# Layer-1 cross attention: weight requests ahead of the key stacks, and the fill of ones behind the first weights

## The chip, the cores and the metric

The kernel runs on one core of one Trainium2 chip. The metric is the device time of one execution in microseconds, as the median of the runs. The core's engines run side by side and meet at semaphores: TensorE (PE, with its weight loads as PEld), VectorE (DVE), ScalarE (ACT), GpSimd (POOL) and SyncE (SP), which here issues DMA transfers. Each engine takes its own instructions in order, so an instruction that waits holds up all behind it on the same engine.

## The reference

The program computes a two-layer perceiver: cross attention, self attention and a feed-forward part, twice, on 256 query rows of width 512 and a context of 4096 rows of width 256. The change touches only the cross attention of layer 1. Cut to it, with the 16 learned rows at the end of the context treated apart:

```python
def _L1_xattn_ref(x, y, ...):                  # H = 16 heads, HD = 32
    kv_dca = (y_dca @ Wkv_dca + bkv_dca).reshape(b, DCA, 2, H, HD)
    q = _ln((x @ Wq + bq).reshape(b, s1, H, HD), qn_w, qn_b)
    kv = jnp.concatenate([y_main @ Wk + bk, y_main @ Wv + bv], axis=-1)
    kv = kv.reshape(b, s2, H, 2 * HD)
    k = _ln(kv[..., :HD], kn_w, kn_b)
    v = kv[..., HD:]
    ctx = _attn(qT, k.transpose(0, 2, 1, 3), v.transpose(0, 2, 1, 3))
    ctx = ctx + DCA_WEIGHT * ctx_dca
    return ctx @ Wo + bo
```

`_ln` is a layer norm over each head's 32 numbers, `_attn` a softmax attention with scale 32 ** -0.5.

## The kernel before, in words

`cross1_attention` treats the 16 heads in 4 groups of 4 heads (`NG`, `HG`), because 4 heads of 32 numbers fill 128 partitions. For each group it goes through the context in 8 chunks (`NCH`) of 512 rows. Chunks are counted through, n = 0 to 31, so group g begins at chunk 8g. Every engine runs its own loop over steps; step n makes the keys and values of chunk n, turns the keys of chunk n-1, finds the greatest scores of chunk n-2 and computes scores, exponentials and values of chunk n-4.

**Weights of a group.** `load_weights(g)` on SP issues two transfers, L1410 for `w_raw` (128x512 numbers, 256 KB, keys' and values' weights) and L1412 for `bk_raw` (the key bias), both counted in `w_loaded`. `w_raw` exists once. VectorE makes from it, in 11 parts (`prepare_weights`), the centred weights split into a high and a low part, `w_hi` and `w_lo`, which exist twice. Part 0 is L1728, the mean over each head, part 2 is L1732, a scaling of that mean, the last part is L1749, and behind it VectorE raises `w_ready`. Group 0's parts stand together ahead of the loop. Those of group g+1 are spread over the loop of group g by `PREPARED_AT`: parts 0 and 1 in step 8g+1 behind the maxima 5 and 7, the rest in the three steps that follow. TensorE's key products L1502 of a group's first chunk wait for `w_ready`.

**Keys.** ScalarE squares a chunk's raw keys (L1656), VectorE sums the squares (L1763), ScalarE makes the reciprocal root, VectorE applies it (L1768), TensorE turns the keys (L1512), ScalarE writes them as `k_hi` (L1631) and `k_lo` (L1635), and GpSimd subtracts one from the other (L1468).

**Stacks.** The score product needs the keys' high, low and high part below each other on 96 partitions. SP puts them there with 12 transfers a chunk, L1431 for `k_hi` and L1436 for `k_lo`, 64 KB each, into `stacks`, once `khi_done` and `klo_done` say that the keys are made. Rows 96 and 97 of `stacks` hold ones; GpSimd fills them once, L1452, before its loop. Only the scores L1553 read them, from step 4 on. The queries' stack is made by 12 transfers as well, L1421.

**Maxima and shifts.** VectorE reads TensorE's scores eight times a step for the greatest value (L1776). After every second chunk it splits the shifts (L1792 to L1798), and TensorE turns them (L1532) before it goes on.

SP's order is written out by hand: weights of group 0, the queries' 12 transfers, then per chunk its 12 stack transfers, and behind those of chunks 0, 8 and 16 the next group's weights.

```python
                if n % NCH == 0 and n // NCH + 1 < NG:
                    sp.wait_ge(w_ready, n // NCH + 1)
                    load_weights(n // NCH + 1)
```

Of the kernel before, what the change touches and what calls it, by code (L numbers as in the profile page):

```python
# [31 lines left out]
NCH = KV // CH  # L32
# [1091 lines left out]
NG = H // HG  # L1124
# [189 lines left out]
def cross1_attention(nc, T, c, probs, qT, q_high, own, attnT, ctxT_hi, ctxT_lo, load_next):  # L1314
# [18 lines left out]
    with ExitStack() as ctx:  # L1333
# [28 lines left out]
        def ring_bank(*unit):  # L1362
            return RING + order.place[unit][0]

        w_loaded, const_loaded, prepared, w_ready, bias_rows_ready, chain_w = map(
            t.sem, ("w_loaded", "const_loaded", "prepared", "w_ready", "bias_rows_ready", "chain_w"))
# [41 lines left out]
        def _(sp):  # L1408
# [8 lines left out]
            for j in range(HG):  # L1417
                heads = queries[:].rearrange("p (g j) s -> p j g s", j=HG)[:, j].bitcast(F32)
                rows = slice(j * HD, (j + 1) * HD)
                for place, part in enumerate((q_high, q_high, qT)):  # L1420
                    sp.dma_start(heads[place * HD:(place + 1) * HD], part[rows]).then_inc(q_landed, 16)  # L1421
            for n in range(N):
                sp.wait_ge(khi_done, n + 1)
                at_least(sp, s_done, 8 * (n - STACKS + 1))
                for a in range(2):
                    if a == 1:
                        sp.wait_ge(klo_done, n + 1)
                    for j in (2 * a, 2 * a + 1):
                        rows = slice(j * HD, (j + 1) * HD)
                        for place in (0, 2):  # L1430
                            sp.dma_start(stacks[place * HD:(place + 1) * HD, n % STACKS, j].bitcast(F32),  # L1431
                                         k_hi[rows, n % 2, :]).then_inc(k_landed[a][n % 2], 16)
                    if a == 0:
                        sp.wait_ge(klo_done, n + 1)
                    for j in (2 * a, 2 * a + 1):
                        sp.dma_start(stacks[HD:2 * HD, n % STACKS, j].bitcast(F32),  # L1436
                                     k_lo[j * HD:(j + 1) * HD, n % 2, :]).then_inc(k_landed[a][n % 2], 16)
                if n % NCH == 0 and n // NCH + 1 < NG:
                    sp.wait_ge(w_ready, n // NCH + 1)
                    load_weights(n // NCH + 1)  # L1440
            sp.wait_ge(kv_done, N)
            load_next(sp)

# [1 line left out]
        def _(pool):  # L1445
# [3 lines left out]
            pool.wait_ge(bias_rows_ready, 3)  # L1449
            nc.gpsimd.memset(row_kinds[0:1, 0:1], 1.0).then_inc(bias_rows_ready, 1)  # L1450
            nc.gpsimd.memset(row_kinds[0:1, 1:2], 0.0).then_inc(bias_rows_ready, 1)
            nc.gpsimd.memset(stacks[STACK:SHIFTED, :, :, :].bitcast(F32), 1.0).then_inc(prepared, 1)  # L1452
            pool.wait_ge(prepared, 1)

# [1109 lines left out]
```

## Time and profile before

| | us |
|---|---|
| median of 3 runs | 1966.64 |
| lowest and highest run | 1965.25, 1971.64 |
| profiled execution | 1965.12 |
| its span in the trace | 1963.4 |
| TensorE busy | 1723.4 (88%) |
| ScalarE busy | 1114.1 (57%) |
| VectorE busy | 1102.2 (56%) |
| GpSimd busy | 285.6 (15%) |

The profile is of one execution, and its times count from the start of its span. The mean granted TensorE clock over the span was 0.917 of full speed. Busy time of an engine is the sum of its instructions; idle time is put down to the event that came last before the waiting instruction started.

### The profile page before, as it was taken

How to read it: one execution, taken by the hardware profiler on the slowest of the kernel's cores; microseconds unless marked ns; L12 is line 12 of the kernel's file. 1: busy time of each engine (PE TensorE's matmuls, PEld its weight loads, DVE VectorE, ACT ScalarE, POOL GpSimd, SP SyncE). 2: the span in 40 equal slices, each digit the busy share in tenths (PEclk: the TensorE clock that was granted, in tenths of full speed). 3: DMA queues.
4: the chain of work that ended last, by engine and by line, in shares of the span. 5: the costliest groups of instructions: out<-in, count | busy, mean ns of one | idle time of the engine just before them, and what ended most of it. 6: DMA issues, size and time to landing. Idle time of an engine off the chain costs nothing. (4 is left out here: it accounts for less than half of the span.)

```text
span 1963.4 us, 32379 instructions
## 1 busy us (share of the span) xinstructions
PE 1723.4 (88%) x10530; PEld 1338.9 (68%) x10530; DVE 1102.2 (56%) x2642; ACT 1114.1 (57%) x2300; POOL 285.6 (15%) x203
## 2 busy tenths in 40 slices
PE   7689999999999999999989997659898999885554
PEld 6478888888888888888847654347676777542322
DVE  3456665555556555566413313447576767438966
ACT  5467777777777777777613201026565666517622
POOL 2000000000000000000000000024445554501900
PEclk9799999999999999999999988669999999985567
DMA  7000000000000000000241320032222222630000
GB/s 270 3 6 7 3 5 5 5 3 5 5 5 3 5 5 5 3 5 4 73 172 69 108 97 23 31 74 71 61 66 66 67 70 66 226 113 1 1 1 11
DMA packets 53762, 89.41 MB, mean 46 GB/s; under 512 B 9489, under 2 KB 19225, under 8 KB 52514
## 3 DMA queue, kind: packets, MB, share of 16 engines
q1 hardware_dynamic: 53666, 88.17, 14.4%
q8 instruction: 55, 0.90, 0.2%
q14 instruction: 41, 0.34, 0.1%
HBM read 60.88 MB, written 0.52 MB: 31 GB/s over the span
## 5 line engine op out<-in xcount | busy, mean ns | idle before, releaser
L488 PE MATMUL cross_pc_ps<-layer_ctx_hl,cross_pt_hi 128*128 128x512 f32 x1024 | 371.3, 402 | 1.9 <-DVE cross_pt_lo L640 1.8
L640 DVE TENSOR_TENSOR cross_pt_lo<-cross_t_ps,cross_pt_hi 128x512 fp32r<-128x512 f32 x256 | 165.6, 687 | 333.2 <-ACT cross_pt_hi L583 333.2
L490 PE MATMUL cross_pc_ps<-layer_ctx_hl,cross_pt_lo 128*128 128x256 f32 x1024 | 286.9, 280 | 0.0
L488 PEld LDWEIGHTS cross_pc_ps<-layer_ctx_hl,cross_pt_hi 128*128 128x128 f32 x1024 | 192.4, 188 | 47.8 <-ACT cross_pt_hi L583 2.5
L1776 DVE TENSOR_REDUCE cross_chunk_max<-cross_ps 128x1 f32<-128x512 f32 (+1 forms) x256 | 171.8, 685 | 85.5 <-PE cross_ps L1523 83.9
L490 PEld LDWEIGHTS cross_pc_ps<-layer_ctx_hl,cross_pt_lo 128*128 128x128 f32 x1024 | 193.3, 189 | 3.7
L1649 ACT ACTIVATE layer1cross_probs<-cross_ps 128x512 f32<-128x512 f32 x256 | 145.4, 596 | 86.5 <-PE cross_ps L1553 80.1
L571 ACT ACTIVATE cross_probs<-cross_probs,cross_negmax 128x512 f32<-128x512 f32 x256 | 183.7, 732 | 2.3 <-DVE cross_negmax L662 2.3
L651 DVE CUSTOM_DVE_ANT_0 cross_probs<-cross_s_ps,cross_rrms 128x512 f32<-128x512 f32 x256 | 166.0, 684 | 17.2 <-ACT cross_rrms L563 9.3
L550 ACT ACTIVATE cross_sq_hi<-cross_k_ps 128x512 fp32r<-128x512 f32 x128 | 76.6, 599 | 169.9 <-PE cross_k_ps L447 169.9
L1460 POOL TENSOR_TENSOR cross_halves<-layer1cross_probs 128x512 f32<-128x512 f32 x120 | 152.8, 1301 | 11.0 <-ACT layer1cross_probs L1649 11.0
L843 POOL MEMSET self0a_mask<- 128x384 f32 x1 | 0.4, 417 | 988.7 <-POOLq L98 988.7
L583 ACT ACTIVATE cross_pt_hi<-cross_t_ps 128x512 fp32r<-128x512 f32 x256 | 137.8, 586 | 10.8 <-PE cross_t_ps L476 10.7
L476 PE MATMUL cross_t_ps<-keep_ident,cross_probs 128*128 128x128 f32 x1024 | 134.3, 273 | 0.0
L476 PEld LDWEIGHTS cross_t_ps<-keep_ident,cross_probs 128*128 128x128 f32 x1024 | 119.8, 141 | 17.9 <-ACT cross_probs L571 1.7
L560 ACT ACTIVATE cross_rrms<-cross_ms_ps,keep_eps 128x512 f32<-128x512 f32 x128 | 88.5, 692 | 65.6 <-PE cross_ms_ps L456 65.6
L466 PE MATMUL cross_s_ps<-cross_k_hi,cross_q_hi 128*128 128x512 f32 x256 | 113.5, 443 | 0.0
L625 DVE TENSOR_TENSOR cross_sq_lo<-cross_squares,cross_sq_hi 128x512 fp32r<-128x512 f32 x128 | 88.4, 691 | 37.0 <-ACT cross_squares L552 36.3
L1523 PE MATMUL cross_ps<-cross_stacks,cross_queries 96*128 96x512 f32 (+1 forms) x256 | 105.9, 434 | 3.3 <-DMA cross_stacks<-cross_k_lo 1.7
L445 PE MATMUL cross_k_ps<-context_ctxT_hi,cross_wk_hi 128*128 128x512 f32 x256 | 101.6, 397 | 4.9 <-DVE cross_wk_lo L612 4.9
L1553 PE MATMUL cross_ps<-cross_queries,cross_stacks 98*128 98x256 f32 x512 | 102.2, 292 | 2.3 <-ACT layer1cross_probs L1649 2.3
L467 PE MATMUL cross_s_ps<-cross_k_lo,cross_q_hi 128*128 128x512 f32 x256 | 103.5, 404 | 0.0
(362 smaller groups left out, 3629.4 us busy)
## 6 DMA issues: line engine op xcount, KB each, us to landing
cross_stacks<-cross_k_hi SPq DMA_DIRECT2D x256, 64.0 KB, 2.0
cross_stacks<-cross_k_lo SPq DMA_DIRECT2D x128, 64.0 KB, 2.0
queries_wq<-in_wq SPq DMA_DIRECT2D x4, 1024.0 KB, 8.7
queries_raw<-in_ctxT SPq DMA_DIRECT2D x4, 1024.0 KB, 7.9
queries_raw<-in_ctx SPq DMA_DIRECT2D x4, 1024.0 KB, 5.6
layer_rows_w<-in_wo SPq DMA_DIRECT2D x4, 1024.0 KB, 7.7
layer_wide_w<-in_wq_s SPq DMA_DIRECT2D x4, 1024.0 KB, 13.0
layer_rows_w<-in_wo_s SPq DMA_DIRECT2D x1, 4096.0 KB
```

Source lines behind the costliest of these rows:

```text
L466: nc.tensor.matmul(s_ps[:, q, :], q_hi[:, rows], k_hi[:], start=True, stop=False)
L476: last = nc.tensor.transpose(t_ps[:, q, j * P:(j + 1) * P], probs[:, q, at:at + P], c["ident"][:])
L488: nc.tensor.matmul(pc_ps[:, q, :], pt_hi[:, q, cols], ctx_hl[:, tile, :], start=(tile == 0), stop=False)
L490: last = nc.tensor.matmul(pc_ps[:, q, 0:CD], pt_lo[:, q, cols], ctx_hl[:, tile, 0:CD], start=False, stop=(tile == NT - 1))
L571: nc.scalar.activation(probs[:, q, cols], probs[:, q, cols], ACT.Exp, bias=negmax[:, q:q + 1], accum_out=chunk_sum[:, q, ch:ch + 1]).then_ ...
L583: nc.scalar.activation(pt_hi[:, q, :], t_ps[:, q, :], ACT.Copy).then_inc(pthi_done, 1)
L640: nc.vector.tensor_tensor(pt_lo[:, q, :], t_ps[:, q, :], pt_hi[:, q, :].bitcast(F32), ALU.subtract).then_inc(ptlo_done, 1)
L651: nc.vector.tensor_tensor_reduce(out=probs[:, q, ch * CH:(ch + 1) * CH], in0=s_ps[:, q, :], in1=rrms[:], scale=1.0, scalar=LOWEST, op0=ALU ...
L1460: nc.gpsimd.tensor_tensor(halves[:, (4 * m + 2 * half + pair) % SUMS, :], probs[:, first % SLOTS, :], probs[:, (first + 2) % SLOTS, :], AL ...
L1523: nc.tensor.matmul(ps[:, ring_bank("max", p, k), 0:width(p)], queries[0:STACK, HG * (p // NCH) + j, q * P:(q + 1) * P], stacks[0:STACK, p ...
L1649: nc.scalar.activation(probs[:, n % SLOTS, :], ps[:, SCORE + n % 2, :], ACT.Exp, scale=SCALE1).then_inc(exp_done, 1)
L1776: nc.vector.tensor_reduce(chunk_max[:, k, p % SPAN:p % SPAN + 1], ps[:, ring_bank("max", p, k), 0:width(p)], AX_X, ALU.max)\
```

## The change

In SP's loop the test, the wait and the two requests for the next group's weights move from behind the chunk's 12 stack transfers to ahead of them, and so also ahead of the waits for that chunk's keys. On GpSimd one wait is added: the fill of rows 96 and 97 with ones waits until `w_ready` is 1. No instruction with work in it is added or removed.

```diff
             for n in range(N):
+                if n % NCH == 0 and n // NCH + 1 < NG:
+                    sp.wait_ge(w_ready, n // NCH + 1)
+                    load_weights(n // NCH + 1)
                 sp.wait_ge(khi_done, n + 1)
                 at_least(sp, s_done, 8 * (n - STACKS + 1))
...
-                if n % NCH == 0 and n // NCH + 1 < NG:
-                    sp.wait_ge(w_ready, n // NCH + 1)
-                    load_weights(n // NCH + 1)
             sp.wait_ge(kv_done, N)
             load_next(sp)
...
             nc.gpsimd.memset(row_kinds[0:1, 1:2], 0.0).then_inc(bias_rows_ready, 1)
+            pool.wait_ge(w_ready, 1)
             nc.gpsimd.memset(stacks[STACK:SHIFTED, :, :, :].bitcast(F32), 1.0).then_inc(prepared, 1)
```

On SP, at the start of the stage, the order was this: group 0's weights, a constant, the queries, chunk 0's stacks, group 1's weights, chunk 1's stacks.

```order
L1410 DMA cross_w_raw<-in_wkv 128x512
L1412 DMA cross_bk_raw<-in_bk 2x128
L1415 DMA cross_affine<-in_affine_k 128x2
L1421 DMA cross_queries<-layer1cross_probs 32x4x256 x12
L1431 DMA cross_stacks<-cross_k_hi 32x512 x4
L1436 DMA cross_stacks<-cross_k_lo 32x512 x2
L1431 DMA cross_stacks<-cross_k_hi 32x512 x4
L1436 DMA cross_stacks<-cross_k_lo 32x512 x2
L1410 DMA cross_w_raw<-in_wkv 128x512
L1412 DMA cross_bk_raw<-in_bk 2x128
```

The same place on SP in the changed program, where lines behind the moved block have other numbers (L1431 is L1434, L1436 is L1439):

```order
L1410 DMA cross_w_raw<-in_wkv 128x512
L1412 DMA cross_bk_raw<-in_bk 2x128
L1415 DMA cross_affine<-in_affine_k 128x2
L1421 DMA cross_queries<-layer1cross_probs 32x4x256 x12
L1410 DMA cross_w_raw<-in_wkv 128x512
L1412 DMA cross_bk_raw<-in_bk 2x128
L1434 DMA cross_stacks<-cross_k_hi 32x512 x4
L1439 DMA cross_stacks<-cross_k_lo 32x512 x2
L1434 DMA cross_stacks<-cross_k_hi 32x512 x4
L1439 DMA cross_stacks<-cross_k_lo 32x512 x2
```

Group 1's two requests moved from behind chunk 0's twelve transfers to directly behind the queries'. At chunks 8 and 16 the same pair moves over the same twelve transfers.

On GpSimd, before its loop, with the waits printed; semaphores are reused through the program and shown by the name of their first use:

```order
L1446 MEMSET cross_bk_rows 128x256
L1447 MEMSET cross_row_kinds 2x1
L1448 MEMSET cross_row_kinds 2x1
L1450 MEMSET cross_row_kinds 1x1 [waits queries0_low_by_dve]
L1451 MEMSET cross_row_kinds 1x1
L1452 MEMSET cross_stacks 2x8192
L1468 TENSOR_TENSOR cross_k_lo<-cross_k_lo,cross_k_hi 128x512 [waits queries0_logvar_done,cross1_prepared]
```

The same place on GpSimd in the changed program, where `queries0_low_by_pool` is the printed name of `w_ready`:

```order
L1446 MEMSET cross_bk_rows 128x256
L1447 MEMSET cross_row_kinds 2x1
L1448 MEMSET cross_row_kinds 2x1
L1450 MEMSET cross_row_kinds 1x1 [waits queries0_low_by_dve]
L1451 MEMSET cross_row_kinds 1x1
L1453 MEMSET cross_stacks 2x8192 [waits queries0_low_by_pool]
L1469 TENSOR_TENSOR cross_k_lo<-cross_k_lo,cross_k_hi 128x512 [waits queries0_logvar_done,cross1_prepared]
```

The fill keeps its place among GpSimd's instructions and gets a wait in front of it.

## Rows read from the trace of the kernel before

**Rows 1.** The page's slices, granted TensorE clock in tenths, 40 equal slices:

```profile
PEclk9799999999999999999999988669999999985567
```

**Rows 2.** Waits from 1270 to 1730: us in total, times, longest us:

```profile
DVE cross_w_mean L1728 <- DMA cross_bk_raw<-in_bk: 26.3, 4, 12.4
PE cross_ps L1532 <- DVE cross_shift_parts L1798: 17.0, 13, 5.7
```

**Rows 3.** Timeline, stage's start: start, length, engine, line, tiles, count, [idle before <-releaser]:

```profile
1275.34 6.92 POOL L1452 MEMSET cross_stacks<- 2x8192 f32 x1
1276.78 0.42 DVE L1728 TENSOR_REDUCE cross_w_mean<-cross_w_raw 128x8 f32<-128x256 f32 x1 [0.46 <-DMA cross_bk_raw<-in_bk]
...
1277.54 4.75 DVE L1732 TENSOR_SCALAR cross_w_mean<-cross_w_mean 128x8 f32<-128x8 f32 x1
...
1285.81 0.58 PE L1502 MATMUL cross_ps<-cross_w_hi,context_ctxT_hi 128*128 128x256 f32 x1 [9.63 <-DVEq L1753]
...
1292.34 0.69 DVE L1763 TENSOR_REDUCE cross_var_sum<-cross_work 128x16 f32<-128x512 f32 x1 [6.64 <-ACT cross_work L1656]
...
1297.11 1.28 POOL L1468 TENSOR_TENSOR cross_k_lo<-cross_k_lo,cross_k_hi 128x512 f32<-128x512 f32 x1 [14.85 <-ACT cross_k_lo L1635]
```

**Rows 4.** One tile, `w_mean`: executions, ns min/median/max, first and last start:

```profile
L1732 DVE TENSOR_SCALAR cross_w_mean<-cross_w_mean x4: 161/162/4755, 1277.5 to 1515.7; 128x8 f32<-128x8 f32 x4
```

**Rows 5.** Timeline of SP's DMA issues, 1272 to 1310:

```profile
1276.35 7.87 SPq L1421 DMA_DIRECT2D cross_queries<-layer1cross_probs  x12
...
1303.89 0.58 SPq L1410 DMA_DIRECT2D cross_w_raw<-in_wkv  x1
```

**Rows 6.** Timeline, filling of the pipeline, ScalarE, VectorE and TensorE:

```profile
1299.89 0.60 ACT L1656 ACTIVATE cross_work<-cross_ps 128x512 f32<-128x512 f32 x1 [2.94 <-PE cross_ps L1504]
...
1306.78 0.42 DVE L1728 TENSOR_REDUCE cross_w_mean<-cross_w_raw 128x8 f32<-128x256 f32 x1 [12.44 <-DMA cross_bk_raw<-in_bk]
...
1307.43 0.66 DVE L1763 TENSOR_REDUCE cross_var_sum<-cross_work 128x16 f32<-128x512 f32 x1
...
1310.16 1.08 PE L1512 MATMUL cross_ps<-keep_ident,cross_work 128*128 128x128 f32 x4 [7.88 <-DVE cross_chunk_max L1776]
...
1321.08 0.63 PE L1512 MATMUL cross_ps<-keep_ident,cross_work 128*128 128x128 f32 x4 [2.55 <-DVE cross_chunk_max L1776]
```

**Rows 7.** Windows: length, busy us of PE, PEld, DVE, ACT, POOL, clock, DMA:

```profile
1310.10:1314.90 4.80, 4.74 (x19) 4.47 (x20) 2.09 (x5) 1.45 (x2) 1.28 (x1) 0.50 0.17 41
1322.00:1324.00 2.00, 2.00 (x10) 1.87 (x8) 1.03 (x3) 1.20 (x2) 0.72 (x1) 0.50 0.12 30
```

**Rows 8.** Timeline around the stall of step 9, SP, VectorE and TensorE:

```profile
1387.77 2.19 SPq L1436 DMA_DIRECT2D cross_stacks<-cross_k_lo  x2
...
1403.07 0.42 DVE L1728 TENSOR_REDUCE cross_w_mean<-cross_w_raw 128x8 f32<-128x256 f32 x1 [6.61 <-DMA cross_bk_raw<-in_bk]
...
1405.58 1.87 PE L1532 MATMUL cross_ps<-keep_ident,cross_shift_parts 128*2 128x128 f32 x8 [5.54 <-DVE cross_shift_parts L1798]
```

**Rows 9.** Timeline, ScalarE's key copies of chunks 8, 9, 16, 17, 24, 25:

```profile
1391.92 0.78 ACT L1631 ACTIVATE cross_k_hi<-cross_ps,cross_affine 128x512 fp32r<-128x512 f32 x1
...
1411.80 0.79 ACT L1631 ACTIVATE cross_k_hi<-cross_ps,cross_affine 128x512 fp32r<-128x512 f32 x1
...
1494.84 0.78 ACT L1631 ACTIVATE cross_k_hi<-cross_ps,cross_affine 128x512 fp32r<-128x512 f32 x1
...
1514.64 0.78 ACT L1631 ACTIVATE cross_k_hi<-cross_ps,cross_affine 128x512 fp32r<-128x512 f32 x1
...
1597.70 0.78 ACT L1631 ACTIVATE cross_k_hi<-cross_ps,cross_affine 128x512 fp32r<-128x512 f32 x1
...
1610.06 0.78 ACT L1631 ACTIVATE cross_k_hi<-cross_ps,cross_affine 128x512 fp32r<-128x512 f32 x1
```

**Rows 10.** Timeline of step 25, VectorE's shifts and TensorE's transposes of them:

```profile
1605.00 1.00 DVE L1798 TENSOR_TENSOR cross_shift_parts<-cross_shift,cross_shift_parts 128x8 f32<-128x8 f32 x1
...
1606.06 1.03 PE L1532 MATMUL cross_ps<-keep_ident,cross_shift_parts 128*2 128x128 f32 x8 [0.25 <-DVE cross_shift_parts L1798]
```

## The prediction

> **What bounds the kernel now.** I read first the page's slices, which give the stage its place: layer 1's cross attention runs from about 1274 to 1720 us of the 1963.4 us span, and the granted TensorE clock, 9 in its other slices, is 6 tenths in the slice of its start (the 27th of 40, 49 us each) [rows 1]. Then the waits between 1270 and 1730 us. Two lines matter there [rows 2]. VectorE stood 26.3 us in four waits in front of `cross_w_mean`, the first step of preparing a group's weights, for the load of the bias row (issued right behind the weights). TensorE stood 17.0 us in front of the shift transposes L1532, the longest 5.7 us; a wait of 7.88 us in front of the key transposes L1512 shows in the timeline [rows 6]. The long ones are what this change aims at. Between them TensorE is the bound: outside the fill of the pipeline and the two stalls it idles a few tenths of a microsecond a step, so time taken off its stalls is time off the stage, and what follows the stage is released by the stage's end.
>
> **Part 1: the fill of ones on GpSimd.** In the program before, GpSimd's fill runs from 1275.34 for 6.92 us, to 1282.26. VectorE's L1732, a multiplication of 128x8 numbers, starts at 1277.54 and takes 4.75 us, ending at 1282.29, when the fill does [rows 3]. The same line takes 0.16 us in its other executions (minimum 161, median 162 ns of four) [rows 4]. So it was held up by the fill, and that costs 4.75 - 0.16 = 4.6 us. All of it is on the path: TensorE's first key product L1502 starts at 1285.81, when VectorE's queue reports the weights ready, and has nothing else in hand. After the change the fill waits for that preparation: it would run from about 1281.2 to 1288.2. What hides it there: GpSimd's next work is the subtraction of keys, at 1297.11 before, so at about 1292.5, 4.3 us after the fill's end; its ones are read first by the scores, far later. VectorE's next work is L1763, at 1292.34 before, so at 1287.7, under the last half microsecond of the fill. That is a reduction, and the reduction L1728 at 1276.78 ran beside the fill in 0.42 us, as long as the one at 1306.78 without it [rows 3, 6]. If L1763 were held all the same it would cost 0.5 us. The gain is 4.6 us, with bounds 4.1 and 4.8.
>
> The Trainium skill, page "SBUF — State Buffer", section "Who interferes with whom", says that a one-input VectorE instruction in a two-port mode and any GpSimd instruction exclude each other for their whole length, and that a reduction never takes part. L1732 against L1728 agrees with it. The same section says that a VectorE instruction with two SBUF inputs contends with a GpSimd instruction that reads SBUF; by that rule the last step of splitting the shifts (L1798, two SBUF inputs) is held once the stall of part 2b is gone, and this case's trace has such a row, which I use below.
>
> **Part 2a: the second group's weights, in the fill of the pipeline.** Before, SP issues them from 1303.89 on, behind all twelve stack transfers of chunk 0 and 1, and VectorE, which has come to the preparation in its fixed order, waits 12.44 us until 1306.78 [rows 5, 6]. Behind that wait stands the variance of chunk 1, L1763, at 1307.43, although ScalarE had its squares ready at 1299.89 + 0.60 = 1300.49 [rows 6]. After the change the two requests stand behind the twelve transfers of the queries, whose issue ends at 1276.35 + 7.87 = 1284.22 [rows 5]; `w_ready` is up by 1281.2, so SP does not wait for it. From issue to VectorE's start was 1306.78 - 1303.89 = 2.9 us, so they land by about 1287.1, perhaps a microsecond later behind the queries' backlog. VectorE asks for them when it has normed chunk 0, at 1306.78 - 12.44 = 1294.34 before, so at 1289.7. Covered, by 1.6 to 2.6 us. L1763 then starts with its squares: 1307.43 - 1300.5 = 6.9 us earlier relative to the work in front. What is late next: TensorE's key transposes L1512, at 1310.16 before with 7.88 us of idle time in front, wait for VectorE's first maxima, which follow VectorE's norming, and that moves by the same 6.9 us. The first score products, whose stacks come by DMA, ended at 1310.16 - 7.88 = 1302.28, ahead of the new place of these maxima, so they leave the 6.9 whole. SP's stack transfers of chunk 0 need keys that are made after L1763 at 1287.7 at the earliest, 3.5 us behind the queries' last issue, and two requests take SP 1.2 us at most (0.58 for the weights [rows 5]), so they delay nothing.
>
> The clock adds a term with two ends. Before, TensorE restarted at 1310.16 at half clock, 0.50 from 1310.1 to 1314.9 [rows 7]. After, it would have 1310.16 - 6.9 - 1299.9 = 3.4 us between chunk 1's key products and this restart, with the two score products among them. The nearest row is the gap of 2.55 us in front of 1321.08 [rows 6], behind which the clock was 0.50 from 1322 to 1324 [rows 7]. By it the clock falls again and nothing is gained; I take 0. The other end is no fall: 4.8 us at half clock would then take 2.4, a gain of 2.4 us. Where the clock rises again at three other restarts can also shift by one or two microseconds, worth about 1 us either way.
>
> **Part 2b: the third and fourth group's weights.** For chunk 8 the requests stood behind that chunk's twelve transfers. VectorE waited 6.61 us until 1403.07, the splitting of the shifts stood behind, and TensorE waited 5.54 us in front of L1532 [rows 8]. After the change they go out when chunk 7's transfers are issued, at 1387.77 + 2.19 = 1389.96 in the old frame. With the 2.9 us from above they land at 1392.9; VectorE asks at 1403.07 - 6.61 = 1396.46. Covered by 3.6 us. Chunk 8's keys are ready at 1391.92 + 0.78 = 1392.7 [rows 9], and SP has issued the two requests (1.2 us at most) by 1391.2, so no stack transfer moves.
>
> The gain isn't the idle time alone, since TensorE came back at half clock. The cleanest price is a whole step against its twin: from ScalarE's key copy of chunk 8 to that of chunk 9 it is 1411.80 - 1391.92 = 19.88 us, for chunks 16 and 17 1514.64 - 1494.84 = 19.80, and for chunks 24 and 25, the same place in the last group, where no weights follow, 1610.06 - 1597.70 = 12.36 [rows 9]. That is 7.5 and 7.4 us. The twin has no weight preparation, though: two small VectorE steps, 0.42 us and one on 2x128 numbers. The first falls in a pause of VectorE; the second could delay the shifts by 0.2 us or so. But in the twin L1798 takes 1.00 us and ends with a GpSimd sum, and TensorE waited 0.25 us for it [rows 10]; a later start under the same sum ends at the same time. So the stall doesn't vanish wholly, its last quarter of a microsecond stays, and the twin already holds it. Sum for the two: 14.9 us, lower bound 14.3.
>
> **Sum.** 4.6 + 6.9 + 14.9 = 26.4 us, from 23.5 (every part at its lower end, a clock that rises later) to 30. The profiled execution took 1965.12 us, so 1938.7; the median of the three runs, 1966.64, gives 1940.2. The median lies 1.5 us above the profiled run with one run of the three at 1971.64; I take the middle, 1939.5 us.
>
> **Rivals.** (A) The stall changes its name: in steps 9 and 17 VectorE with the two added steps becomes late for the shifts, and TensorE waits 2 us or more in front of L1532 in each. For it: the steps with first preparation never ran without the stall. Against: in the steps that hold the other parts of the preparation nothing lengthens. Price: 4 to 7 us given back, 1943.5 to 1946.5.
>
> (B) Clock: TensorE's restart in the fill finds the full clock, which gives 2.4 us more and up to 2 elsewhere: 1935 to 1937. For it: the idle time shrinks from 7.88 to about 1 us in one piece. Against: rows 6 and the fall behind 2.55 us.
>
> (C) The load for group 1 lands late behind the queries' transfers. From 1289.7 on each microsecond costs one; a delay of 3 us would leave 1.4 us lost, 7 would lose 5: 1941 to 1945.
>
> (D) It doesn't do what it says: the waits of VectorE move away but TensorE's stalls were set by something else that came at the same time. Then only the 4.6 us remain, 1935 + 27 = 1962. Against: in both stalls every step between the landing and TensorE's restart follows at once.
>
> (E) Slower: SP's requests for weights in front of the stacks hold these up. It decides if SP still has the requests in hand when the keys of the chunk are made; then each of the three loads delays twelve transfers by at most the 2.9 us from its request to its use, 3 x 2.9 = 8.7 us, and if the gains above were hidden as well it would end at 1975. The point is 1392.7 against 1391.2 at chunk 8, 1.5 us of slack, and the stacks are wanted a whole step later, so I give it little.
>
> **How the numbers follow.** Forecast as worked out, 0.62; A 0.12; B 0.13; C 0.05; D 0.05; E with its like 0.03. The range takes in the forecast, B, C and most of A: 1934 to 1946.5. A measurement of this kernel tells about 0.3% (5.9 us) from no change; all but D and E are beyond it: faster 0.93, same 0.05, slower 0.02.
>
> **What would show it.** L1732's maximum falls to about 0.16 us, and the fill stands at 1281 to 1288 with L1763 unhindered. The waits of `cross_w_mean` for a load fall from 26.3 us to about 0.5, the one at the stage's start. L1512's wait of 7.9 falls to about 1, L1532's long ones to about 0.3. The key copies of chunks 0 and 1 stand 6.9 us closer together, those of 8 and 9 and of 16 and 17 about 12.4. The other steps keep their length. I am wrong if one of the 12.4 comes out above 14, or if a new wait of TensorE for stack transfers appears.

## The result and the profile after

The changed kernel takes 1944.45 us (median of 4 runs, 1941.45 to 1945.74) against 1967.95 us for the kernel before (4 runs, 1965.25 to 1971.64). The ratio is 0.9878, with a 95% interval from 0.9863 to 0.9894: 24.0 us less, between 20.9 and 27.0. The forecast was 1939.5 us, with a range from 1934.0 to 1946.5, so the time lies inside it and 5 us above its middle. A second series of the same program gave 1939.87 us (4 runs, 1939.83 to 1946.25) and a ratio of 0.9864 (0.9845 to 0.9883). The two medians of one program are 4.6 us apart, and the time goes with the clock: in the second series the granted clock over the span was 0.922 to 0.923 in the three runs at 1939.8 to 1939.9 us and 0.919 in the run at 1946.25.

The profiled execution took 1943.73 us. Its page, first line and granted clock by slices (the first 15 us of the stage lie mostly in the 27th slice, whose digit is 6 before and after: half clock is still granted there; the eight digits behind it are 9 in both):

```profile
span 1942.0 us, 32379 instructions
...
PEclk9799999999999999999998989769999999985567
```

The stage's start, from the timeline (start, length, engine, line, operation, tiles, count, idle before and its releaser). It answers to [rows 3]; lines behind the moved block have numbers one to three higher:

```profile
1279.45 0.42 DVE L1729 TENSOR_REDUCE cross_w_mean<-cross_w_raw 128x8 f32<-128x256 f32 x1 [0.61 <-DMA cross_bk_raw<-in_bk]
...
1280.21 0.17 DVE L1733 TENSOR_SCALAR cross_w_mean<-cross_w_mean 128x8 f32<-128x8 f32 x1
...
1283.90 6.92 POOL L1453 MEMSET cross_stacks<- 2x8192 f32 x1 [6.09 <-DVEq L1754]
...
1283.90 0.58 PE L1503 MATMUL cross_ps<-cross_w_hi,context_ctxT_hi 128*128 128x256 f32 x1 [5.20 <-DVEq L1754]
...
1290.81 0.69 DVE L1764 TENSOR_REDUCE cross_var_sum<-cross_work 128x16 f32<-128x512 f32 x1 [7.01 <-ACT cross_work L1657]
...
1292.72 0.41 DVE L1729 TENSOR_REDUCE cross_w_mean<-cross_w_raw 128x8 f32<-128x256 f32 x1
```

The scaling takes 0.17 us in place of 4.75, the fill runs beside TensorE's first key products, and the reduction in its last stretch (L1764, 1290.81, the fill ends at 1290.82) takes its usual 0.69 us. The second `w_mean`, which waited 12.44 us for its load in [rows 6], follows VectorE's norming with no wait.

SP's issues, to compare with [rows 5] and [rows 8]:

```profile
1278.87 7.85 SPq L1421 DMA_DIRECT2D cross_queries<-layer1cross_probs  x12
1286.76 0.59 SPq L1410 DMA_DIRECT2D cross_w_raw<-in_wkv  x1
1287.40 0.30 SPq L1412 DMA_DIRECT2D cross_bk_raw<-in_bk  x1
1294.36 2.47 SPq L1434 DMA_DIRECT2D cross_stacks<-cross_k_hi  x4
...
1382.55 0.59 SPq L1410 DMA_DIRECT2D cross_w_raw<-in_wkv  x1
1383.18 0.31 SPq L1412 DMA_DIRECT2D cross_bk_raw<-in_bk  x1
1385.68 2.41 SPq L1434 DMA_DIRECT2D cross_stacks<-cross_k_hi  x4
```

Both pairs of requests are out well ahead of the stack transfers behind them: SP is idle 6.7 us after the first pair and 2.2 us after the second.

The end of step 9 answers to [rows 8] and to the twin in [rows 10]:

```profile
1389.32 0.41 DVE L1729 TENSOR_REDUCE cross_w_mean<-cross_w_raw 128x8 f32<-128x256 f32 x1
...
1392.17 1.01 DVE L1799 TENSOR_TENSOR cross_shift_parts<-cross_shift,cross_shift_parts 128x8 f32<-128x8 f32 x1
...
1393.23 1.03 PE L1533 MATMUL cross_ps<-keep_ident,cross_shift_parts 128*2 128x128 f32 x8 [0.25 <-DVE cross_shift_parts L1799]
```

TensorE's wait fell from 5.54 to 0.25 us, and its transposes take 1.03 us in place of 1.87, at full clock. The line before it shows where the last quarter of a microsecond comes from: L1799 takes 1.01 us, as in the twin.

TensorE's restart in the fill answers to the 7.88 us wait in [rows 6] and to [rows 7]. The line is from the timeline, the windows give length, busy us of PE, PEld, DVE, ACT, POOL, clock, DMA share and GB/s:

```profile
1301.69 0.63 PE L1513 MATMUL cross_ps<-keep_ident,cross_work 128*128 128x128 f32 x4 [1.37 <-DVE cross_chunk_max L1777]
```

```profile
1301.70:1303.70 2.00, 1.81 (x11) 1.44 (x12) 1.21 (x3) 1.34 (x2) 0.00 (x0) 1.00 0.27 66
1303.90:1307.20 3.30, 3.30 (x15) 3.11 (x14) 1.54 (x3) 0.00 (x0) 1.25 (x1) 0.50 0.40 99
```

The wait fell from 7.88 to 1.37 us. The restart found the full clock (four transposes in 0.63 us, 1.08 before), and half clock came 2 us later.

Steps of the stage in each trace, worked out from the starts of ScalarE's key copies ([rows 9], L1632 after). "Start to first key" is from the stage's first TensorE instruction (L1486) to the first key product, the stage ends with the first product of the output projection (L717):

| us | before | after | gain |
|---|---|---|---|
| start to first key product | 11.57 | 7.13 | 4.44 |
| first key product to key copy 0 | 9.70 | 9.66 | 0.04 |
| key copy 0 to 1 | 15.77 | 8.80 | 6.97 |
| 1 to 2 | 10.47 | 10.82 | -0.35 |
| 2 to 3 | 11.17 | 12.68 | -1.51 |
| 8 to 9 | 19.88 | 12.36 | 7.52 |
| 16 to 17 | 19.80 | 12.35 | 7.45 |
| all other steps together (26) | 309.06 | 309.08 | -0.02 |
| key copy 31 to the output | 42.12 | 42.46 | -0.34 |
| stage | 449.54 | 425.34 | 24.20 |

The stage gained 24.2 us, the span 1963.4 - 1942.0 = 21.4. The other 2.8 us are lost in code that the change leaves alone, 2.5 of them before the stage begins (its first instruction is at 1276.77, before it was at 1274.24).

### The profile page after: what moved, and what is told of

Same layout as the page of the kernel before. It is cut to its first block and busy times, and to the rows that moved or that the text cites. A ratio compares the mean times of both kernels' runs of the same rounds, so it can differ in the third digit from the quotient of the medians.

```text
span 1942.0 us, 32379 instructions
## 1 busy us (share of the span) xinstructions
PE 1722.9 (89%) x10530; PEld 1340.0 (69%) x10530; DVE 1100.7 (57%) x2642; ACT 1113.1 (57%) x2300; POOL 285.6 (15%) x203
```

## The experiments

Every kernel below was measured beside the kernel before on the same chip; the experiments fell on three chips. "Early loads alone", "group 1's load late" and "loads half way" are the changed kernel with one thing put back or moved, the rows with extra products are the changed kernel with products added, the other experiments are the kernel before with one thing changed. There is one trace of the kernel before, and all gains in the stage are counted from it. The stages were taken apart in the same way:

| us | start to first key | to key copy 0 | 0 to 1 | 1 to 2 | 2 to 3 | 8 to 9 | 16 to 17 | 31 to output | stage |
|---|---|---|---|---|---|---|---|---|---|
| before | 11.57 | 9.70 | 15.77 | 10.47 | 11.17 | 19.88 | 19.80 | 42.12 | 449.54 |
| after | 7.13 | 9.66 | 8.80 | 10.82 | 12.68 | 12.36 | 12.35 | 42.46 | 425.34 |
| after, second series | 7.05 | 8.21 | 8.16 | 10.41 | 11.18 | 12.37 | 12.36 | 43.35 | 422.18 |
| fill's wait alone | 7.12 | 9.66 | 15.92 | 10.89 | 11.31 | 19.97 | 19.89 | 42.22 | 446.07 |
| the same, second series | 7.15 | 9.65 | 15.82 | 10.91 | 11.33 | 20.01 | 19.94 | 42.18 | 446.05 |
| early loads alone | 11.57 | 9.71 | 8.42 | 9.77 | 11.66 | 12.36 | 12.36 | 43.82 | 428.79 |
| group 1's load late | 7.06 | 9.65 | 15.73 | 11.01 | 11.38 | 12.37 | 12.36 | 43.62 | 432.27 |
| loads half way | 6.95 | 8.36 | 8.84 | 10.34 | 10.98 | 13.98 | 14.02 | 46.04 | 428.62 |
| fill in four pieces | 9.77 | 9.02 | 15.75 | 10.38 | 11.16 | 19.54 | 19.52 | 41.95 | 446.34 |
| scalings with two tensors | 7.07 | 9.66 | 15.78 | 10.96 | 11.36 | 20.12 | 19.79 | 42.22 | 446.00 |
| extra products in the fill | 6.97 | 6.91 | 8.41 | 9.65 | 9.92 | 12.36 | 12.37 | 40.86 | 416.55 |
| and at the end | 7.17 | 6.93 | 8.41 | 9.65 | 10.41 | 12.37 | 12.37 | 40.72 | 417.20 |

### The fill's wait alone

```diff
--- kernel before
+            pool.wait_ge(w_ready, 1)
             nc.gpsimd.memset(stacks[STACK:SHIFTED, :, :, :].bitcast(F32), 1.0).then_inc(prepared, 1)
```

> The kernel before with only GpSimd's new wait: the fill of ones stands behind the first weights, the loads stay where they were. My theory (the fill held VectorE's L1732 and nothing else): L1732's maximum is 0.16-0.17 us in place of 4.75, the first key product comes 4.4 us sooner behind the stage's start (11.6 to 7.2 us), both 6.6 us waits and the 12.4 us wait for loads stay, the stage is 4.4 us shorter (449.6 to about 445.2), the time about 4.4 us under before, ratio 0.998. Rival (the time was given back in the fill of the pipeline, because the second group's weights then wait for SP all the same): the first key product comes sooner, but the key copy of chunk 1 does not, and the stage keeps 449 to 450 us.

Measured: 1960.51 us (5 runs) against 1967.3 (8 runs), ratio 0.9956 (0.9941 to 0.9972), where the stage was 3.47 us shorter. The stage agrees with the theory: the first key product comes 4.45 us sooner, 1 us of it is given back in small pieces from there on (0.15 to 0.4 us in the first steps, 0.1 us in each of the two stalls), and the waits for loads are all there. The time is lower than the stage explains, so the same kernel was measured again.

> The kernel with the fill's wait alone once more, because its median lay 6.8 us under that of before where its stage was 3.5 us shorter. My theory (4.4 us on the path, the rest runs of before that lie high): stage 444.5 to 446.5 us, ratio 0.9965 to 0.9985. Rival (the fill alone is worth more than the trace of the stage shows): ratio under 0.9960 again.

Measured: 1961.7 us (6 runs) against 1968.59 (10 runs), ratio 0.9969 (0.9957 to 0.9982), stage 446.05 us. The stage's 3.5 us would be a ratio of 0.9982, at the edge of the second interval and outside the first. The second interval is 3.5 to 8.5 us, the first 5.5 to 11.6; the traces show 3.5 in the stage, and what the rest is was not found. The traced executions don't stand for the medians: that of before took 1965.12 us, 2.2 and 3.5 us under the two medians of before, and the first one here 1963.38, the slowest of its five runs, so that the two differ by only 1.7 us. The ten runs of before in the second series lie between 1965.0 and 1970.74 us, with a granted clock from 0.917 to 0.915. The timeline of the second trace:

```profile
1277.00 0.42 DVE L1729 TENSOR_REDUCE cross_w_mean<-cross_w_raw 128x8 f32<-128x256 f32 x1 [0.61 <-DMA cross_bk_raw<-in_bk]
...
1277.76 0.17 DVE L1733 TENSOR_SCALAR cross_w_mean<-cross_w_mean 128x8 f32<-128x8 f32 x1
...
1302.42 0.42 DVE L1729 TENSOR_REDUCE cross_w_mean<-cross_w_raw 128x8 f32<-128x256 f32 x1 [12.07 <-DMA cross_bk_raw<-in_bk]
...
1305.80 1.09 PE L1513 MATMUL cross_ps<-keep_ident,cross_work 128*128 128x128 f32 x4 [7.91 <-DVE cross_chunk_max L1777]
```

The hold on the scaling is gone, and the wait for group 1's weights with TensorE's 7.91 us behind it is as it was in [rows 6]. The two parts of the change touch different waits.

### The early loads alone

```diff
--- changed kernel
-            pool.wait_ge(w_ready, 1)
             nc.gpsimd.memset(stacks[STACK:SHIFTED, :, :, :].bitcast(F32), 1.0).then_inc(prepared, 1)
```

> The changed kernel with GpSimd's wait taken out again: the fill stands in its old place, the loads are early. My theory (the parts add up): L1732 takes 4.75 us again, the waits for loads other than the first are gone, the key copies of chunks 0 and 1 are 8.8 us apart, those of 8 and 9 and of 16 and 17 12.36; the stage takes 449.6 - 7.0 - 7.5 - 7.45 = 427.6 plus or minus 2 for the clock in the fill of the pipeline, the ratio 0.989 to 0.990. Rival (the fill of ones hid part of the gain, since both meet in the same stretch): the stage takes 430 or more. If the clock's longer fall at step 3, which cost 1.5 us in the changed kernel, comes from the loads it is here again; if it is a matter of where in time the restart falls, it may be gone or different.

Measured: 1947.97 us (4 runs), ratio 0.9897 (0.9876 to 0.9918), stage 428.79 us, 20.75 under before. With the 3.47 us of the fill alone that is 24.2, what the whole change gained in the stage. The parts add up, though that they do so to 0.1 us is luck: the stage of one and the same program moves by 3.2 us between its two traces (below). The timeline has the hold again and no wait at the second `w_mean`:

```profile
1275.47 6.92 POOL L1452 MEMSET cross_stacks<- 2x8192 f32 x1
...
1277.77 4.64 DVE L1732 TENSOR_SCALAR cross_w_mean<-cross_w_mean 128x8 f32<-128x8 f32 x1
...
1294.38 0.41 DVE L1728 TENSOR_REDUCE cross_w_mean<-cross_w_raw 128x8 f32<-128x256 f32 x1
```

The step from chunk 2 to 3 takes 11.66 us here, not 12.68, but the long half-clock stretch is here as well: the granted clock was 0.50 from 1311.7 to 1318.4 us, and that of the changed kernel was 0.51 over 7.0 us. It only began earlier in the step. So this run doesn't tell whether the early loads bring it; the second trace of the changed kernel does.

### Group 1's load late, the others early

```diff
--- changed kernel
-                if n % NCH == 0 and n // NCH + 1 < NG:
+                if n > 0 and n % NCH == 0 and n // NCH + 1 < NG:
                     sp.wait_ge(w_ready, n // NCH + 1)
                     load_weights(n // NCH + 1)
...
+                if n == 0:
+                    sp.wait_ge(w_ready, 1)
+                    load_weights(1)
```

> The changed kernel, with only group 1's weights requested where they were before, behind chunk 0's stacks and ahead of chunk 1's. My theory: the wait of VectorE for this load is back at about 12.4 us and the key copies of chunks 0 and 1 are 15.8 us apart, the two later stalls stay away (12.36 each), the stage takes 425.4 + 5.1 to 7.0 = 430.5 to 432.4 us: the lower end if the long half-clock stretch at step 3 is gone, as it was before. Rival (the early loads of groups 2 and 3 are worth less without the first): steps 9 and 17 longer than 13.

Measured: 1950.76 us in one run, stage 432.27 us, inside the stated interval. Chunk 0 to 1 takes 15.73 us again, VectorE waits 11.98 us and TensorE 7.84 us, and steps 9 and 17 stay at 12.4. So 6.93 us of the whole belong to this one request (15.73 against 8.80; against the second trace of the changed kernel, 8.16, it is 7.57):

```profile
1304.94 0.42 DVE L1732 TENSOR_REDUCE cross_w_mean<-cross_w_raw 128x8 f32<-128x256 f32 x1 [11.98 <-DMA cross_bk_raw<-in_bk]
...
1308.32 1.09 PE L1516 MATMUL cross_ps<-keep_ident,cross_work 128*128 128x128 f32 x4 [7.84 <-DVE cross_chunk_max L1780]
```

### The later loads half way

```diff
--- changed kernel
-                if n % NCH == 0 and n // NCH + 1 < NG:
+                if n == 0 and n // NCH + 1 < NG:
...
                 for a in range(2):
+                    if a == 1 and n > 0 and n % NCH == 0 and n // NCH + 1 < NG:
+                        sp.wait_ge(w_ready, n // NCH + 1)
+                        load_weights(n // NCH + 1)
                     if a == 1:
                         sp.wait_ge(klo_done, n + 1)
```

> The changed kernel, with the weights of groups 2 and 3 requested behind the first six of the chunk's twelve stack transfers. The loads should land some 2.7 to 3.0 us behind VectorE's question. My theory (the stall of TensorE is the lateness less 1.1 us of cover, and the clock falls only behind a long enough one): VectorE waits 2.7 to 3.0 us in each, TensorE 1.5 to 2.0 us in front of the shift transposes, the clock does not fall, steps 9 and 17 take 13.9 to 14.4 us. Rival (the cost of lateness is in proportion, 7.5 us for 6.6): 15.3 to 15.8 us. Second rival (VectorE has slack there): 12.4.

Measured: VectorE waited 2.94 us at chunk 8, TensorE 1.87 us, and the two steps took 13.98 and 14.02 us, as the theory had it. From the timeline and, last, the window behind the restart (length, busy us of PE, PEld, DVE, ACT, POOL, clock, DMA share, GB/s):

```profile
1388.69 0.42 DVE L1732 TENSOR_REDUCE cross_w_mean<-cross_w_raw 128x8 f32<-128x256 f32 x1 [2.94 <-DMA cross_bk_raw<-in_bk]
...
1390.98 0.17 DVE L1802 TENSOR_TENSOR cross_shift_parts<-cross_shift,cross_shift_parts 128x8 f32<-128x8 f32 x1
...
1391.20 1.03 PE L1536 MATMUL cross_ps<-keep_ident,cross_shift_parts 128*2 128x128 f32 x8 [1.87 <-DVE cross_shift_parts L1802]
```

```profile
1391.00:1396.00 5.00, 4.63 (x42) 3.36 (x43) 4.05 (x8) 2.94 (x7) 0.00 (x0) 1.00 0.07 16
```

For the kernel before, the window behind the 5.54 us wait was this:

```profile
1405.00:1410.00 5.00, 4.42 (x26) 2.11 (x27) 2.76 (x7) 1.11 (x3) 0.00 (x0) 0.50 0.02 3
```

A wait of 1.87 us costs 1.6 us more than the 0.25 that is always there, and the clock stays full. A wait of 5.54 us costs 7.5: 5.3 of idle time, and by subtraction 2.2 for the half clock behind it. Lateness is not priced in proportion, which is why the whole step of the twin was the right measure and the idle time was not. This holds for these steps, where TensorE had long been at full clock; in the fill half clock also came behind waits of 2.5 us.

### The fill in four pieces, in its old place

```diff
--- kernel before
-            nc.gpsimd.memset(stacks[STACK:SHIFTED, :, :, :].bitcast(F32), 1.0).then_inc(prepared, 1)
-            pool.wait_ge(prepared, 1)
+            for part in range(STACKS):
+                nc.gpsimd.memset(stacks[STACK:SHIFTED, part, :, :].bitcast(F32), 1.0).then_inc(prepared, 1)
+            pool.wait_ge(prepared, STACKS)
...
-                    pe.wait_ge(prepared, 1)
+                    pe.wait_ge(prepared, STACKS)
```

> The kernel before, with the fill of ones in its old place but written as four fills of 2x2048 numbers in place of one of 2x8192. My theory (VectorE's L1732 is held until the one GpSimd instruction that runs ends): each fill takes about 1.75 us, L1732 is held until the end of the one that it meets, 0.2 to 1.9 us, or is let in between two of them and holds the next, so the first key product comes 7.3 to 9 us behind the stage's start in place of 11.6. Rival (GpSimd keeps VectorE out as long as it has fills in its queue): 4.6 us again and 11.6.

Measured: 1961.43 us in one run, with one of before at 1968.50; the stage is 3.2 us shorter, the first key product 9.77 us behind the stage's start, 0.8 above the stated interval and 1.8 under before. The timeline says why:

```profile
1275.06 7.08 POOL L1453 MEMSET cross_stacks<- 2x2048 f32 x4
...
1277.41 1.22 DVE L1733 TENSOR_SCALAR cross_w_mean<-cross_w_mean 128x8 f32<-128x8 f32 x1
1278.66 1.73 DVE L1735 TENSOR_SCALAR cross_b_mean<-cross_b_mean 2x4 f32<-2x4 f32 x1
1280.42 0.43 DVE L1737 TENSOR_TENSOR cross_w_raw<-cross_w_raw,cross_w_mean 128x256 f32<-128x256 f32 x1
```

Four fills in 7.08 us are 1.77 us each, so they end at about 1276.8, 1278.6, 1280.4 and 1282.1 (an estimate from equal lengths). The first scaling is let in at the end of the second fill and ends at 1278.63, the next one, which is ready at once, is held through the whole third fill and ends at 1280.39. VectorE is let in between two fills, then GpSimd goes first again: the hold is per instruction, as the theory had it, but here it fell on both scalings, which stand in a row. I had counted one. The addition behind them, L1737, with two inputs, was not held beside the fourth fill: 0.43 us, against 0.42 where no fill runs.

### Scalings with two tensors, the fill in its old place

```diff
--- kernel before
-                    last = nc.vector.tensor_scalar(w_mean[:], w_mean[:], -1.0 / HD, None, ALU.mult)
+                    last = nc.vector.tensor_tensor(w_mean[:], w_mean[:], minus_share[:], ALU.mult)
...
-                    last = nc.vector.tensor_scalar(b_mean[:], b_mean[:], -1.0 / HD, None, ALU.mult)
+                    last = nc.vector.tensor_tensor(b_mean[:], b_mean[:], minus_share[0:2, 0:HG], ALU.mult)
...
-                    last = nc.vector.tensor_scalar(bk_raw[:], bk_raw[:], of_raw, None, ALU.mult)
+                    last = nc.vector.tensor_tensor(bk_raw[:], bk_raw[:], of_raw.to_broadcast([2, P]), ALU.mult)
...
+            nc.vector.memset(minus_share[:], -1.0 / HD).then_inc(chain_w, 1)
+            dve.wait_ge(chain_w, 1)
             split_queries()
```

`minus_share` is a new tile that holds the constant; VectorE fills it once, at the stage's start.

> The kernel before, fill and loads in their old places, with the three scalings by a constant in VectorE's preparation (L1732, L1734, L1744) written as products of two tensors in SBUF. The Trainium skill (page SBUF — State Buffer, section Who interferes with whom) has such an instruction contend only with a GpSimd instruction that reads SBUF, and a fill reads nothing. By that rule: the scalings take 0.2 to 0.4 us beside the fill, the first key product comes about 7.2 us behind the stage's start, with the fill unmoved. Rival (the fill holds every VectorE instruction that uses two tensors in SBUF too): 4.6 us in the first scaling and 11.6 again.

Measured: 1960.77 us in one run, with one of before at 1968.50, first key product at 7.07 us, stage 446.00:

```profile
1274.45 6.93 POOL L1453 MEMSET cross_stacks<- 2x8192 f32 x1
...
1276.73 0.17 DVE L1733 TENSOR_TENSOR cross_w_mean<-cross_w_mean,cross_minus_share 128x8 f32<-128x8 f32 x1
1276.93 0.15 DVE L1735 TENSOR_TENSOR cross_b_mean<-cross_b_mean,cross_minus_share 2x4 f32<-2x4 f32 x1
```

The same arithmetic in the same place beside the same fill, in another form of instruction, isn't held at all. It gives what moving the fill gives (446.00 against 446.07 and 446.05 us), so the fill cost nothing but this hold. The rule of the Trainium skill (page "SBUF — State Buffer", section "Who interferes with whom"), that an instruction with two SBUF inputs contends only with a GpSimd instruction that reads SBUF, agrees with the 0.17 us here beside a fill, which reads nothing, and with the 1.01 us of L1799 beside a GpSimd sum.

### The changed kernel again

> The changed kernel once more, for a second trace and more runs. My theory (2.2 us of the forecast 26.4 were lost to where TensorE's clock rises and falls, which differs between executions of the same program): the first key product 7.1 us behind the stage's start, steps 9 and 17 at 12.36 again, but the step from chunk 2's to chunk 3's keys, 12.7 us in the first trace, anywhere from 11.0 to 12.7; the stage 423.5 to 427. Rival (the early start itself causes the longer half-clock stretch at that step): 12.7 again. Ratio 0.986 to 0.990.

Measured: 1939.87 us, ratio 0.9864, stage 422.18 us, 3.2 us shorter than in the first trace of the same program. The steps 9 and 17 are the same to 0.01 us. All of the difference lies in the fill and at the stage's end, where TensorE restarts after idle time: 1.45 us up to key copy 0, 0.64, 0.41 and 1.50 us in the three steps behind it, with 0.9 given back at the end. Between the first two key copies the mean granted clock was 0.81 in the first trace and 1.00 in the second. The windows of the step from chunk 2 to 3, first trace, then second:

```profile
1314.00:1321.00 7.00, 6.82 (x27) 6.21 (x27) 3.90 (x8) 0.63 (x1) 1.27 (x1) 0.51 0.36 89
```

```profile
1310.00:1313.50 3.50, 3.50 (x15) 3.20 (x15) 1.57 (x3) 1.45 (x2) 1.27 (x1) 0.52 0.19 47
```

TensorE was at half clock for 7.0 us in the one and for 3.5 us in the other, behind the same last wait (2.54 and 2.55 us in front of the key transposes). In the step before, where the clock was the same (a mean of 0.84 in both), the times still differ by the 0.41 us; that isn't explained. The rival, that the early start itself brings the long stretch, falls.

### Extra products where TensorE waits

```diff
--- changed kernel
+            def keep_busy(count):
+                for i in range(count):
+                    nc.tensor.matmul(ps[:, SCORE + i % 2, :], ctxT_hi[:, 0, 0:P], ctxT_hi[:, 0, 0:CH],
+                                     start=True, stop=True)
...
             turn_own()
+            keep_busy(BUSY[0])
             for n in range(STEPS + 1):
                 m, p = n - LAG, n - order.max_lag
+                if 1 <= n <= 3:
+                    keep_busy(BUSY[n])
...
+                if n in (2, 3):
+                    keep_busy(BEFORE_TURN[n - 2])
                 if 0 <= n - 1 < N:
                     turn_keys(n - 1)
```

with `BUSY = (11, 11, 6, 0)` and `BEFORE_TURN = (5, 11)`.

> The changed kernel with 44 extra products of 128x512 on TensorE whose results nobody reads, in banks that are unused until step 4: 11 ahead of the first key product, 11 ahead of step 1, 6 and 5 ahead of step 2's scores and key transposes, 11 ahead of step 3's key transposes. They stand where TensorE waited, and keep it at work. My theory (the half clock of the pipeline's fill is the price of those waits): the clock is full from the first key product to step 4, chunk 0's keys come 2 to 3 us sooner, the step from chunk 2 to 3 takes about 9 to 10 us, the stage 418 to 421 us, ratio 0.984 to 0.986. Rival (the fill is bound by the stack transfers and VectorE, not by TensorE's clock): the clock is full but the stage keeps 424 or more.

Measured: 1939.1 us (5 runs), ratio 0.9842 (0.9828 to 0.9856), stage 416.55 us, 5.6 and 8.8 us under the two traces of the changed kernel. The windows from 1283 to 1318, without the extra products (the first trace; the second has a clock of 0.86) and with them:

```profile
1283.00:1318.00 35.00, 25.68 (x126) 23.02 (x127) 14.76 (x27) 9.17 (x18) 10.73 (x4) 0.74 0.39 92
```

```profile
1283.00:1318.00 35.00, 29.00 (x184) 24.80 (x183) 20.67 (x41) 10.25 (x20) 10.79 (x4) 1.00 0.48 112
```

The clock is full all through the fill of the pipeline, key copy 0 comes 2.75 us sooner, the step from chunk 2 to 3 takes 9.92 us. Not all of the 5.6 and 8.8 us is the fill's: up to key copy 3 the stage gained 7.2 us on the first trace and 3.1 on the second (41.86 us against 49.09 and 45.01), and 1.6 and 2.5 us came in the stretch behind the last key copy, where no product was added and the mean granted clock was 0.95 against 0.92 and 0.88. So the half clock of the fill is worth 3 to 7 us in this stage, depending on the trace it is held against, and it comes from the waits. Step 1 to 2 stays at 9.65 us in both kernels with extra products. TensorE waits 1.44 us for a stack transfer in front of its first score products, between key copies 0 and 1, and 0.85 us for one between 1 and 2: probably the next bound of the fill, which no run here tests.

### And at the stage's end

The last kernel with `keep_busy_late` products of 96 rows by 512 columns in the banks of the keys, which are free by then:

```diff
+                    if n > N and i % 2 == 1:
+                        keep_busy_late(1)
                     if n < N:
                         keys_values(n, (0, 5, 10, 15, 20, 24)[i - 2], (5, 10, 15, 20, 24, 28)[i - 2])
...
                 if 0 <= m - 1 < N:
                     sums(m - 1)
+            keep_busy_late(12)
```

That is 24 products more: one behind each of three score pairs in four steps, and twelve behind the last sums.

> The one with extra products in the fill, and further ones at the stage's end: one of 96 rows by 512 columns behind three of the eight score pairs in each step that makes no keys, and 12 behind the last sums, where TensorE waits 3.8 us for the division. My theory: the stretch from the last key copy to the output product, 42.1 to 46.0 us in the traces so far, takes 40 to 41, the whole 1 to 4 us less than with the products in the fill alone. Rival (TensorE has no slack between the score pairs, so that each extra product delays the next by its 0.2 us): the same or 1 to 3 us more.

Measured: 1934.46 us (4 runs), ratio 0.9826 (0.9811 to 0.9841). This beats both kernels: its interval lies wholly under those of the two series of the changed kernel. But not where I had expected it. The stretch from the last key copy to the output product is 40.72 us against 40.86: nothing, although the mean granted clock rose from 0.95 to 1.00 in it. What gained is the projection that follows. With the fill's products alone, then with those at the end:

```profile
1695.77 7.75 PE L717 MATMUL out_y_ps<-layer1out_wo,layer1out_attnT 128*128 128x512 f32 x14 [3.81 <-PEq L1335]
...
1710.48 1.97 PE L142 MATMUL norm_turned<-keep_ident,norm_xn 128*128 128x128 f32 x8 [3.81 <-DVE norm_xn L123]
```

```profile
1695.50 6.25 PE L717 MATMUL out_y_ps<-layer1out_wo,layer1out_attnT 128*128 128x512 f32 x14 [0.87 <-PEq L1335]
...
1708.79 1.97 PE L142 MATMUL norm_turned<-keep_ident,norm_xn 128*128 128x128 f32 x8 [3.81 <-DVE norm_xn L123]
```

From the projection's start to the next transposes it is 14.7 us against 13.3, 1.4 us less: in its first 3 us the granted clock was 0.50 with the fill's products alone (1695.8 to 1698.8) and 1.00 with those at the end. The spans differ by 4.2 us, of which 0.9 lie ahead of the stage. Between the two series with extra products the intervals overlap, so what the late ones are worth beyond those 1.4 us is not settled.

## Why the prediction was right

**What bounds the stage.** Right. The two later stalls and the wait in the fill were all on the path; outside them and the fill of the pipeline no step up to the last key copy changed by more than 0.03 us.

**The fill of ones.** Forecast 4.6 us, bounds 4.1 and 4.8; measured 4.44 to the first key product. The cause was named rightly, and two experiments show it from other sides: cut into pieces the fill holds piece by piece, and beside another form of the instruction it holds nothing. Its new place was free, as argued; VectorE's reduction in its last stretch wasn't delayed. Only the 4.4 us don't arrive whole: alone, they are 3.5 at the stage's end in both its traces. The prediction gave nothing back behind the first key product.

**The second group's weights.** Forecast 6.9, measured 6.97 between the key copies of chunks 0 and 1, and 6.9 for this request alone (15.73 against 8.80). To a tenth that is luck: the second trace of the same program has 8.16 us for this step, 7.6 less than before. The text put the old requests behind "chunk 0 and 1"; they stood behind the twelve transfers of chunk 0 alone, as the rows and the order show.

**The third and fourth group's weights.** Forecast 7.5 and 7.4, measured 7.52 and 7.45. Taking the whole step against its twin was what made this right: the idle time alone (5.5 us each) would have missed the half clock behind it. The agreement to 0.1 us is better than the stall repeats: in the four other traces in which these steps stall they take 19.52 to 20.12 us, 7.2 to 7.8 over the twin. The half-way kernel shows the two terms apart. The two preparation steps that the twin lacks cost nothing, and the last 0.25 us stayed, with L1799 at 1.01 us, as the twin had it. Rival A (the stall changes its name) fell.

**The clock.** This is the term that was mis-sized. I took 0 for it, with 2.4 us as a gain and "about 1 us either way" for other restarts. In the first trace the steps from chunk 1 to 3 lost 1.9 us, and 0.3 went at the stage's end. Of the 1.9, 1.5 lie in the step from 2 to 3, where the mean granted clock was 0.73 against 0.85 before; the other 0.35, in the step from 1 to 2, is not the clock's length at half (means of 0.84 and 0.82) and stays open. In the second trace the same program was 3.2 us faster. The stretch from the last key copy to the output shows the price of the clock best, since its work is the same in every kernel but the last, which is left out:

| trace | mean granted clock | us |
|---|---|---|
| extra products in the fill | 0.95 | 40.86 |
| before | 0.92 | 42.12 |
| after | 0.92 | 42.46 |
| after, second series | 0.88 | 43.35 |
| early loads alone | 0.88 | 43.82 |
| loads half way | 0.81 | 46.04 |

So one trace of before against one of after can carry 3 us of clock that belongs to neither, and more outside the stage: its first instruction lies between 1273.3 and 1279.2 in the twelve traces, behind code that is the same in all. The terms summed to 26.4 us; the first trace's stage has 24.2, the second's 27.4.

**Rivals.** B (the restart finds the full clock) came true in its words and not in its price. In both traces the four transposes at the restart took 0.63 us, at full clock. But half clock came 2 us later in the first trace and 1 us later in the second, as the prediction expected by its row of 2.55 us, and no 2.4 us show in the step behind it. C (the load comes late behind the queries' transfers) fell: the requests went out at 1286.76, VectorE asked at 1292.72, 6.0 us later, and did not wait. D and E fell with the steps that moved: SP was idle behind its requests, and no stack transfer was late for them. TensorE's one wait for a stack transfer in the stage, in front of its first score products, was 1.72 us before and 1.34 in the first trace; the 2.94 us of the second come with products that ended sooner at the higher clock. The median, 1944.45, lies above 1939.5 for the clock in the stage, for what is lost in code that didn't change (in the traced run the stage began 2.5 us later), and for the two before medians (1966.64 of three runs, then 1967.95 of four). The second series' 1939.87 hits the forecast, and that one series does and the other doesn't is chance; in ratios the forecast's 26.4 us would be 0.9866, inside both intervals.

## What to carry to other kernels

A transfer should be requested when its target comes free, not behind the transfers that happen to be written ahead of it; look for the moment at which the issuing queue is idle anyway. When a small instruction takes thirty times its usual length in one of its executions, look at what the other engine of the pair was doing and when it ended: the cure may be another place for one of them or another form of the instruction. Price a removed stall by the whole step against a twin without it, because a wait of TensorE can also cost the half clock behind it: here one of 5.54 us did and one of 1.87 us didn't in steps at full clock, while in the fill of the pipeline waits of 2.5 us did. And take a second trace before reading a difference of 3 us in a stage of 425.

## What the runs showed of the hardware that I had not expected

- The hold between VectorE and GpSimd alternated here. With four fills in a row GpSimd didn't keep VectorE out for all of them: each scaling was let in at a fill's end (1.22 and 1.73 us), and the next fill went ahead of the next scaling.
- The same program, behind a wait of the same 2.5 us, ran 7.0 us at half clock in one execution and 3.5 us in another, which made the step 1.5 us longer; with the other differences in the clock it moved a stage of 425 us by 3.2 us.
- Products whose result nobody reads pay for themselves where TensorE waits: 44 of them raised the granted clock of the fill from 0.74 and 0.86 in two traces to 1.00 and shortened the fill by 3.1 to 7.2 us. With 24 more at the stage's end, twelve of them in front of a projection, its first 14 products took 6.25 us in place of 7.75.
